# Decay exponents of a chunked scan on VectorE, from broadcast rows of cumulated sums

## The chip, the cores and the metric

The kernel runs on one core of a Trainium2 chip. The metric is the time of one execution in microseconds (us) on the device. Engines are named as in the profile: PE (TensorE, with PEld for its weight loads), DVE (VectorE), ACT (ScalarE), POOL (GpSimd) and SP (the engine that issues all DMAs here).

## What is computed

The input x has 128 tokens of 512 features. Three blocks follow each other, each adding to the residual: a cross attention over 2048 context rows, a Mamba-2 mixer, and a mixture of eight experts with the top two taken. The change lies in the mixer, whose core is

```python
A = -jnp.arange(1, H + 1, dtype=jnp.float32)
dt = jnp.clip(jax.nn.softplus(dt + dt_bias), DT_MIN, DT_MAX)
dA = jnp.swapaxes(dtc, 2, 3) * A[None, None, :, None]
cs = jnp.cumsum(dA, axis=-1)
seg = cs[..., :, None] - cs[..., None, :]
Lmat = jnp.where(tri, jnp.exp(seg), 0.0)
scores = jnp.einsum('bclhn,bcshn->bchls', Cc, Bc) * Lmat
Ydiag = jnp.einsum('bchls,bcshp->bclhp', scores, xdt)
```

There are 128 heads in 8 groups of 16, and one chunk of 128 tokens. So each head needs a 128 x 128 matrix of decays exp(cs[l] - cs[s]), which is masked and multiplied with a score matrix that its group shares. The difference is held at or below zero before the exponential, since only the masked half counts.

## The kernel before, in words

The program is written engine by engine, with semaphores by hand; each engine takes its instructions in the order in which its function stands. Attention takes the first 150 us of the profile, the mixer runs from there to about 365 us, the experts fill the rest.

The mixer first projects B and C (`project`, line 1188), and makes dt, dA and the cumulated sums of all heads (a matmul with a triangle, line 1196). `cs_parts` (line 780) splits these sums on DVE into three bf16 parts, SP stores them to DRAM, and for every group `stack_cs` (line 341) loads them as 48 rows of a stationary operand `csl` and 3 rows of a moving operand `csr`. One bf16 matmul per four heads then gives the differences in PSUM (`segments`, line 1225, four of 512 columns in a group, banks 4 and 5). ACT takes them out with Relu of the negative (`clamps`, line 560) into `em`, and makes the exponential (`decays`, line 571); DVE multiplies with the masked scores (line 884).

A loop over the 8 groups (`group` in each engine's function; groups 0, 1 and 7 are written out, 2 to 6 are a loop) does the following, where the first half of a group's step finishes the group before:

- PE: x projection (`project(wx)`, 64 matmuls), segments 0 and 1, the output projection of the group before (`out_proj`, line 1200, three passes of 8 matmuls, with segments 2 and 3 ahead of the third pass), four transposes of x, the first half of the gate projection (`gates`), the sum of squares of the group before (`sum_over_partitions`, line 1223), four transposes, the second half of the gates, and 16 pairs of products of decays with x (line 1281), called y below.
- DVE: `gated` (lines 813, 816), the low part of an operand (`operand_low`, line 830), the two halves of a convolution with four taps (`conv`, line 776, 12 instructions each), `sum_squares` (line 823), x times dt (`times_dt`, line 861), the four products on `em` (line 884), x times dt of the second half, and two small ones. In group 7 `expert_low` (line 845) stands ahead of the products on `em`.
- ACT: the high part of the operand (line 557), the first taps (`take`, line 525), the square (line 544), clamps 0 and 1, the two SiLU of the convolution (line 530), clamps 2 and 3, a table load and four exponentials, another table load, SiLU of the two halves of the gates in PSUM (line 605) and four copies of the output weights (`weights_high`, line 549).
- POOL: the low parts of the output weights (`weights_low`, line 431, four instructions a group; the last two of a group wait until DVE's `operand_low` is done), x times D (`skip_term`, line 426), which waits for the SiLU of the second half, and small ones.
- SP: three loads of 2 MB a group (wx, wo, wg), each when its buffer comes free, and the two small loads of `stack_cs` between wo and wg.

The sum of squares has to be there when PE comes to it between the two halves of the gates, and y waits for all four products on `em` and both halves of x times dt.

## Time and profile before

| | us |
|---|---|
| median of 3 runs | 401.26 (400.78 to 403.62) |
| the profiled execution's own time | 399.59 |
| its span from the first to the last instruction | 397.8 |

The profile is one execution. Its span lies 1.8 us below its own time, and that time is 1.7 us below the median of the runs. In the timeline a row merges equal instructions that follow each other: start, time from the first start to the last end, engine, line, operation, tiles, count, and in brackets the idle time before it with what ended it.

### The profile page before, as it was taken

What the parts mean: (1) busy time and instruction counts of PE and PEld (TensorE: products, weight loads), DVE (VectorE), ACT (ScalarE), POOL (GpSimd) and SP (SyncE); (2) the same over time, 40 slices, a digit from 0 to 9 for tenths busy, and PEclk for the clock granted to TensorE, in tenths of its full rate; (3) what the DMA queues carried; (4) which work ended last, traced back from release to release, by engine and by line L of the source; (5) the groups of instructions that cost most, each with busy time, mean ns of one, the idle gap of its engine ahead of it and who ended that gap; (6) DMA issues with size and microseconds to landing.
All of it is one profiled execution on the core that took longest, in us unless ns stands there. A gap on an engine that the chain in (4) does not pass through costs nothing.

```text
span 397.8 us, 7889 instructions
## 1 busy us (share of the span) xinstructions
PE 384.5 (97%) x2704; PEld 277.0 (70%) x2704; DVE 284.6 (72%) x588; ACT 280.2 (70%) x491; POOL 105.4 (27%) x76
## 2 busy tenths in 40 slices
PE   7999999999999999999999999999999999999996
PEld 2668522222222238998999898998989999886686
DVE  1658687887887135996874868677595875977995
ACT  1240587777877733668987888798787978989822
POOL 1600100000000000003735646264553735741000
PEclk9999999999999999999999999999999999999999
DMA  8813499874440000696596776858767696190000
GB/s 288 351 31 58 76 368 330 273 251 139 130 139 0 1 2 0 222 339 241 203 354 250 237 281 234 309 211 315 294 234 248 217 367 231 37 386 0 2 0 26
DMA packets 12156, 76.30 MB, mean 192 GB/s; under 512 B 3832, under 2 KB 5240, under 8 KB 7144
## 3 DMA queue, kind: packets, MB, share of 16 engines
q1 hardware_dynamic: 12136, 76.04, 54.0%
q8 instruction: 12, 0.20, 0.2%
q14 instruction: 8, 0.07, 0.1%
HBM read 71.74 MB, written 0.36 MB: 181 GB/s over the span
## 4 chain that ended last, share of the span: by engine, by line
PE 84%; DVE 6%; DMA 3%; issue 2%; ACT 2%; SPq 2%; POOL 0%; ACTq 0%; POOLq 0%
PE ps L1188 31%; PE ps L1216 11%; PE ps L1046 7%; PE ps L1323 5%; PE ps L1012 5%; PE ps L1035 5%; PE ps L1281 4%; PE ps L1000 4%; PE ps L967 3%; DMA arena_a<-in_ctx 2%; PE ps L1230 2%; PE ps L1267 2%; SPq L289 2%; DVE small L688 2%; DMA arena_b<-arena_b 1%
## 5 line engine op out<-in xcount | busy, mean ns | idle before, releaser
L688 DVE TENSOR_REDUCE small<-ps 128x1 f32<-128x1024 f32 x64 | 76.6, 1222 | 17.8 <-PE ps L1012 15.8
L431 POOL TENSOR_TENSOR wo_low<-wo,wo_high 128x1024 fp32r<-128x1024 f32 x30 | 70.9, 2385 | 37.1 <-ACT wo_high L549 21.6
L501 ACT ACTIVATE arena_a<-ps 128x512 f32<-128x512 f32 x128 | 68.7, 601 | 16.3 <-PE ps L1035 15.3
L1188 PE MATMUL ps<-xT,wg 128*128 128x128 f32 x576 | 67.1, 275 | 0.0
L1188 PEld LDWEIGHTS ps<-xT,wg 128*128 128x128 f32 x576 | 65.7, 192 | 0.0
L1188 PE MATMUL ps<-xT,wx 128*128 128x128 f32 x512 | 59.2, 277 | 0.0
L1188 PEld LDWEIGHTS ps<-xT,wx 128*128 128x128 f32 x512 | 57.8, 192 | 1.2 <-issue 1.2
L776 DVE SCALAR_TENSOR_TENSOR arena_b<-ps,cpar,arena_b 128x127 f32<-128x127 f32 (+2 forms) x168 | 44.3, 340 | 2.8 <-ACT arena_b L525 2.3
L1035 PE MATMUL ps<-arena_b 98*128 98x512 bf16 x128 | 40.7, 382 | 2.4 <-ACT arena_b L483 0.7
L549 ACT ACTIVATE wo_high<-wo 128x1024 fp32r<-128x1024 f32 x32 | 31.9, 1044 | 14.4 <-DMA wo<-in_wout 14.4
L1035 PEld LDWEIGHTS ps<-arena_b 98*128 98x128 bf16 x128 | 11.9, 96 | 43.2 <-ACT arena_a L501 29.3
L1012 PE MATMUL ps<-arena_b 96*128 96x512 bf16 x128 | 38.1, 380 | 0.5 <-DMA arena_b<-arena_b 0.5
L1046 PE MATMUL ps<-arena_a,arena_b 128*32 128x512 f32 x256 | 35.2, 604 | 0.0
L426 POOL TENSOR_TENSOR arena_b<-arena_b,par 128x1024 f32<-128x1024 f32 x8 | 15.3, 1913 | 50.2 <-ACT arena_b L530 50.2
L404 POOL COPY arena_b<-bc 128x256 f32<-128x256 f32 x8 | 3.1, 400 | 88.5 <-PE ps L1046 61.1
L884 DVE TENSOR_TENSOR arena_b<-arena_b 128x512 f32<-128x512 f32 x32 | 20.0, 686 | 9.0 <-ACT arena_b L575 9.0
L830 DVE SCALAR_TENSOR_TENSOR yw_low<-arena_b,cpar,yw_high 128x128 fp32r<-128x128 f32 x64 | 18.4, 347 | 9.6 <-ACT yw_high L557 9.5
L813 DVE TENSOR_TENSOR arena_b<-ps,arena_b 128x512 f32<-128x512 f32 x16 | 11.0, 688 | 18.1 <-ACT ps L605 18.1
L525 ACT ACTIVATE arena_b<-ps,cpar 128x128 f32<-128x128 f32 x56 | 20.8, 453 | 0.0
L776 DVE SCALAR_TENSOR_TENSOR arena_b<-ps,par,arena_b 128x127 f32<-128x127 f32 (+2 forms) x72 | 19.0, 340 | 2.0 <-ACT arena_b L525 1.9
L1012 PEld LDWEIGHTS ps<-arena_b 96*128 96x128 bf16 x128 | 11.5, 98 | 11.8 <-issue 5.8
L557 ACT ACTIVATE yw_high<-arena_b,cpar 128x128 fp32r<-128x128 f32 x64 | 19.5, 387 | 0.0
(161 smaller groups left out, 595.5 us busy)
## 6 DMA issues: line engine op xcount, KB each, us to landing
wx<-in_wx SPq DMA_DIRECT2D x8, 2048.0 KB, 7.7
wg<-in_wg SPq DMA_DIRECT2D x8, 2048.0 KB, 7.8
wo<-in_wout SPq DMA_DIRECT2D x8, 2048.0 KB, 7.7
we<-in_we SPq DMA_DIRECT2D x8, 1024.0 KB, 9.8
arena_a<-in_ctx SPq DMA_DIRECT2D x3, 1024.0 KB, 12.1
arena_b<-arena_b SPq DMA_DIRECT2D x42, 64.0 KB, 2.4
wg<-in_wbc SPq DMA_DIRECT2D x1, 2048.0 KB, 12.0
wo<-in_wbc SPq DMA_DIRECT2D x1, 2048.0 KB, 9.5
```

The lines of the kernel that those rows point to most:

```text
L431: pool.tensor_tensor(wo_l[:, 2 * q:2 * q + 2], wo_v[:, 2 * q:2 * q + 2], wo_h[:, 2 * q:2 * q + 2], ALU.subtract).then_inc(wol_ready, 1)
L501: act.activation(pb[:, b % 8], ps[:, score_bank(s, b), :], ACT.Exp, scale=SCALE).then_inc(probs, 1)
L525: act.activation(xs[:, HB * h + b], ps[:, banks + h, P * b:P * b + P], ACT.Identity, scale=cp[:, HB * h + b, 3:4], bias=cp[:, HB * h + b, ...
L549: act.activation(wo_h[:, 2 * q:2 * q + 2], wo_v[:, 2 * q:2 * q + 2], ACT.Copy).then_inc(woh_ready, 1)
L688: dve.tensor_reduce(mx[:, c:c + 1], ps[:, 2 * (c % 2):2 * (c % 2) + 2, :], AX.XY, ALU.max).then_inc(row_maxed, 1)
L776: dve.scalar_tensor_tensor(xs[:, b, late:], ps[:, banks + h, P * j:P * j + P - late], cp[:, b, k:k + 1], xs[:, b, late:], ALU.mult, ALU.ad ...
L884: dve.tensor_tensor(em[:, c], em[:, c], cbm[:, bass.ds(g, 1)].to_broadcast([P, 4, P]), ALU.mult).then_inc(em_ready, 1)
L1012: last = pe.matmul(ps[:, 2 * (c % 2) + j, :], kq[0:KROWS, s, KCOLS + P * r:KCOLS + P * r + P], kq[0:KROWS, s, at:at + 512], start=True, st ...
L1035: pe.matmul(ps[:, score_bank(s, b), :], kq[0:KROWS + MROWS, s, P * b:P * b + P], kq[0:KROWS + MROWS, s, KCOLS:], start=True, stop=True).th ...
L1046: last = pe.matmul(ps[32 * j:32 * j + 32, 6, :], vw[:, s, 4 * grp + j], pb[:, (4 * grp + j) % 8], start=grp == 0, stop=grp == 3, tile_posi ...
L1188: last = pe.matmul(ps[:, banks + b // HB, P * (b % HB):P * (b % HB) + P], w[:, b, k], xT[:, k], start=k == 0, stop=k == KC - 1)
L1216: last = pe.matmul(ps[:, 6, :], (yw_l if n == 1 else yw_h)[:, b], (wo_l if n == 2 else wo_h)[:, b], start=n == 0 and b == 0, stop=n == 2 a ...
```

## The change

- The cumulated sums are kept in fp32. DVE copies them from PSUM once (`csrow`, heads by tokens); PE transposes them once, and DVE copies the result to `cscol` (tokens by heads). SP stores `csrow` to DRAM, and for each group one DMA spreads the group's 16 rows (8 KB) to all 128 partitions (`csd`, 1 MB written).
- `decay_exponents` on DVE: for each head one `tensor_scalar` of 128 x 128 fp32, from SBUF to SBUF, takes the row minus this partition's column value and the minimum with zero. There are 16 in a group, between the two halves of the convolution.
- The four `segments` matmuls of a group and the four `clamps` on ACT are gone, and with them `cs_parts`, the constants in `csl` and `csr` and their loads. ACT's exponential reads `em` without a sign; the SiLU of the second half of the convolution now stands behind the exponentials.
- SP loads the next group's rows when the exponents of this group are done. PE's wait for `u_done` (the PSUM banks of y) moves from ahead of the segments to ahead of y.
- The warming matmuls read another constant tile.

```diff
-        csl = sb("csl", [P, P], BF16)
-        csr = sb("csr", [P, GH * P], BF16)
+        cscol = sb("cscol", [P, P])
...
-            def stack_cs(g):
-                sp.dma_start(csl[CPARTS:CPARTS + GH * CPARTS, :],
-                             d["cs"][bass.ds(g * GH, GH)].rearrange("h c n -> (h c) n")).then_inc(ld_cs, 16)
-                sp.dma_start(csr[0:CPARTS, :].rearrange("c (h n) -> c h n", h=GH),
-                             d["cs"][bass.ds(g * GH, GH)].rearrange("h c n -> c h n")).then_inc(ld_cs, 16)
-            sp.wait_ge(cs_step, 4)
-            sp.dma_start(d["cs"], csparts).then_inc(cs_stored, 16)
+            def load_cs(g):
+                sp.dma_start(csd_s, d["cs"][bass.ds(g, 1)].to_broadcast([P, GH * P])).then_inc(ld_cs, 16)
+            sp.wait_ge(cs_step, 1)
+            sp.dma_start(d["cs"].rearrange("g (h n) -> (g h) n", h=GH), csrow).then_inc(cs_stored, 16)
             sp.wait_ge(cs_stored, 16)
-            sp.wait_ge(ld_csconst, 32)
-            stack_cs(0)
+            load_cs(0)
...
                 if not last:
-                    sp.wait_ge(seg_psum, g * 4 + 4)
-                    stack_cs(g + 1)
+                    sp.wait_ge(clamped, g * 4 + 4)
+                    load_cs(g + 1)
                     sp.wait_ge(gate_psum, g * 2 + 2)
...
             def decays(g):
                 for c in range(4):
                     act.wait_ge(clamped, g * 4 + c + 1)
-                    act.activation(em[:, c], em[:, c], ACT.Exp, scale=-1.0).then_inc(decay_done, 1)
+                    act.activation(em[:, c], em[:, c], ACT.Exp).then_inc(decay_done, 1)
...
                     take(g + 2, 1, 0, cpar)
-                    clamps(g, (0, 1))
-                else:
-                    clamps(g, range(4), first=True)
                 if last:
                     act.wait_ge(ld_we, 16 * (NE - SLOTS))
                     expert_high(0)
-                for h in range(2):
-                    silu(g + 2, h, xs)
-                if not first:
-                    clamps(g, (2, 3))
+                silu(g + 2, 0, xs)
                 decays(g)
+                silu(g + 2, 1, xs)
...
-            cs_parts()
+            dve.wait_ge(cs_psum, 1)
+            dve.tensor_copy(csrow, ps[:, 7, P:2 * P]).then_inc(cs_step, 1)
             for h in range(2):
                 conv(1, h, par_v[:, 1], banks=2)
+            dve.wait_ge(cst_psum, 1)
+            dve.tensor_copy(cscol[:], ps[:, 4, 0:P]).then_inc(cs_step, 1)
+
+            def decay_exponents(g, first=False):
+                dve.wait_ge(ld_cs, g * 16 + 16)
+                if first:
+                    dve.wait_ge(cs_stored, 16)
+                for c in range(4):
+                    for j in range(4):
+                        last = dve.tensor_scalar(em[:, c, j], csd[:, c, j], cscol[:, bass.ds(g * GH + (4 * c + j), 1)],
+                                                 0.0, ALU.subtract, ALU.min)
+                    last.then_inc(clamped, 1)
...
                     conv(2, 0, par_v[:, 2])
                     masked_cb()
+                    dve.wait_ge(cs_step, 2)
+                    decay_exponents(g, first=True)
                     conv(2, 1, par_v[:, 2])
                     dve.wait_ge(cb_ready, 2)
                 else:
-                    for h in range(2):
-                        conv(g + 2, h, cpar)
+                    conv(g + 2, 0, cpar)
+                    decay_exponents(g)
+                    conv(g + 2, 1, cpar)
                     sum_squares(g - 1, first=second)
...
-                    pe.matmul(ps[:, bank, :], identb[:], csr[:, 0:512], start=True, stop=True)
+                    pe.matmul(ps[:, bank, :], identb[:], steady, start=True, stop=True)
...
             project(wc_v, 2, proj_psum)
+            pe.wait_ge(cs_step, 1)
+            pe.transpose(ps[:, 4, 0:P], csrow, ident).then_inc(cst_psum, 1)
...
                 if first:
-                    pe.wait_ge(ld_cs, 32)
-                    segments(g, (0, 1))
                     pe.wait_ge(silu_done, 4)
...
-                    segments(g, (2, 3))
                     gates(g, first=True, halves=(0,))
                 else:
-                    pe.wait_ge(u_done, g * 2)
-                    pe.wait_ge(ld_cs, g * 32 + 32)
-                    segments(g, (0, 1))
-                    out_proj(g - 1, first=second, between=g)
+                    out_proj(g - 1, first=second)
...
                 pe.wait_ge(em_ready, g * 4 + 4)
                 pe.wait_ge(xdt_ready, g * 2 + 2)
+                if not first:
+                    pe.wait_ge(u_done, g * 2)
```

The change writes code in another order on DVE and ACT. DVE in group 1, from the low part of the operand to x times dt of the second half. Before:

```order
L830 SCALAR_TENSOR_TENSOR yw_low<-arena_b,cpar,yw_high 128x128 x8
L776 SCALAR_TENSOR_TENSOR arena_b<-ps,cpar,arena_b 128x127 x4
L776 SCALAR_TENSOR_TENSOR arena_b<-ps,cpar,arena_b 128x126 x4
L776 SCALAR_TENSOR_TENSOR arena_b<-ps,cpar,arena_b 128x125 x4
L776 SCALAR_TENSOR_TENSOR arena_b<-ps,cpar,arena_b 128x127 x4
L776 SCALAR_TENSOR_TENSOR arena_b<-ps,cpar,arena_b 128x126 x4
L776 SCALAR_TENSOR_TENSOR arena_b<-ps,cpar,arena_b 128x125 x4
L823 TENSOR_REDUCE sqs<-arena_b 128x128
L861 TENSOR_TENSOR arena_b<-ps,dt 128x512
L884 TENSOR_TENSOR arena_b<-arena_b 128x512 x4
L861 TENSOR_TENSOR arena_b<-ps,dt 128x512
```

The same place on DVE in the changed kernel (its lines are 743 to 864 of that file):

```order
L807 SCALAR_TENSOR_TENSOR yw_low<-arena_b,cpar,yw_high 128x128 x8
L750 SCALAR_TENSOR_TENSOR arena_b<-ps,cpar,arena_b 128x127 x4
L750 SCALAR_TENSOR_TENSOR arena_b<-ps,cpar,arena_b 128x126 x4
L750 SCALAR_TENSOR_TENSOR arena_b<-ps,cpar,arena_b 128x125 x4
L770 TENSOR_SCALAR arena_b<-arena_b,cscol 128x128 x16
L750 SCALAR_TENSOR_TENSOR arena_b<-ps,cpar,arena_b 128x127 x4
L750 SCALAR_TENSOR_TENSOR arena_b<-ps,cpar,arena_b 128x126 x4
L750 SCALAR_TENSOR_TENSOR arena_b<-ps,cpar,arena_b 128x125 x4
L800 TENSOR_REDUCE sqs<-arena_b 128x128
L838 TENSOR_TENSOR arena_b<-ps,dt 128x512
L864 TENSOR_TENSOR arena_b<-arena_b 128x512 x4
L838 TENSOR_TENSOR arena_b<-ps,dt 128x512
```

The 16 new instructions (`arena_b` holds `em` and `csd`) stand ahead of the convolution's second half, and so ahead of the sum of squares and all that follows. ACT in group 0, from the clamps to the weights' high parts. Before:

```order
L568 ACTIVATE arena_b<-ps 128x512 x4
L530 ACTIVATE arena_b<-arena_b 128x512 x2
L575 ACT_TABLE_LOAD
L575 ACTIVATE arena_b<-arena_b 128x512 x4
L605 ACT_TABLE_LOAD
L605 ACTIVATE ps<-ps 128x512
```

The same place on ACT in the changed kernel:

```order
L520 ACTIVATE arena_b<-arena_b 128x512
L554 ACT_TABLE_LOAD
L554 ACTIVATE arena_b<-arena_b 128x512 x4
L520 ACT_TABLE_LOAD
L520 ACTIVATE arena_b<-arena_b 128x512
L579 ACTIVATE ps<-ps 128x512
```

The four clamps are gone, the exponentials stand between the two SiLU of the convolution, and the number of table loads is the same.

## Rows read from the trace of the kernel before

**Rows 1.** The page, part 1: busy time, share and count of each engine.
```profile
PE 384.5 (97%) x2704; PEld 277.0 (70%) x2704; DVE 284.6 (72%) x588; ACT 280.2 (70%) x491; POOL 105.4 (27%) x76
```

**Rows 2.** The chain that ended last, group 3 to 4: start, us, what.
```profile
267.81 0.43 PE ps L1230 x2
...
271.90 0.45 PE ps L1230 x2
```

**Rows 3.** Timeline of group 3 to 4, several engines.
```profile
258.50 1.97 PE L1281 MATMUL ps<-arena_b 128*64 128x128 f32 x32
259.21 0.58 ACT L605 ACTIVATE ps<-ps 128x512 f32<-128x512 f32 x1
...
266.33 4.75 POOL L431 TENSOR_TENSOR wo_low<-wo,wo_high 128x1024 fp32r<-128x1024 f32 x2 [2.25 <-DVE yw_low L830]
266.41 6.48 DVE L776 SCALAR_TENSOR_TENSOR arena_b<-ps,cpar,arena_b 128x127 f32<-128x127 f32 x24 [0.24 <-ACT arena_b L525]
...
272.80 1.21 DVE L823 TENSOR_REDUCE sqs<-arena_b 128x128 f32<-128x1024 f32 x1
...
273.75 1.91 POOL L426 TENSOR_TENSOR arena_b<-arena_b,par 128x1024 f32<-128x1024 f32 x1 [2.67 <-ACT arena_b L530]
...
276.63 2.50 DVE L884 TENSOR_TENSOR arena_b<-arena_b 128x512 f32<-128x512 f32 x4 [1.17 <-ACT arena_b L575]
...
278.03 0.28 PE L1223 MATMUL ps<-small,sqs 128*128 128x1 f32 x2
...
279.05 0.68 DVE L861 TENSOR_TENSOR arena_b<-ps,dt 128x512 f32<-128x512 f32 x1
...
282.31 1.97 PE L1281 MATMUL ps<-arena_b 128*64 128x128 f32 x32
```

**Rows 4.** Groups of instructions on DVE, shapes apart: busy us, mean ns, idle before.
```profile
L776 DVE SCALAR_TENSOR_TENSOR arena_b<-ps,cpar,arena_b 128x127 f32<-128x127 f32 x56 | 15.7, 344 | 2.8 <-ACT arena_b L525 2.3
...
L748 DVE SCALAR_TENSOR_TENSOR arena_b<-arena_b 128x128 f32<-128x128 f32 x1 | 0.3, 293 | 0.0
...
L763 DVE TENSOR_SCALAR dt<-dt 128x128 f32<-128x128 f32 x1 | 0.2, 227 | 0.0
```

**Rows 5.** Timelines where DVE and POOL overlap, and where they don't.
```profile
10.14 6.48 POOL L401 MEMSET arena_b<- 128x768 f32 x4
...
11.34 1.65 DVE L664 CAST identb<-cst 128x128 bf16<-128x128 f32 x1 [0.18 <-DMA cst<-in_cst]
...
165.90 0.23 DVE L787 CAST arena_b<-arena_b 128x128 bf16<-128x128 f32 x1
...
345.16 1.91 POOL L426 TENSOR_TENSOR arena_b<-arena_b,par 128x1024 f32<-128x1024 f32 x1 [2.68 <-ACT arena_b L530]
...
346.70 2.62 DVE L845 TENSOR_TENSOR we_low<-we,we_high_x 128x1024 fp32r<-128x1024 f32 x2
...
368.96 2.35 DVE L845 TENSOR_TENSOR we_low<-we,we_high_x 128x1024 fp32r<-128x1024 f32 x2
```

**Rows 6.** Timeline of group 0, DVE and PE.
```profile
177.37 0.69 DVE L800 TENSOR_TENSOR arena_b<-ps,cst 128x512 f32<-128x512 f32 x1 [0.20 <-PE ps L1253]
...
187.06 1.97 PE L1281 MATMUL ps<-arena_b 128*64 128x128 f32 x32 [0.91 <-DVE arena_b L861]
```

**Rows 7.** Timeline of group 7 and behind it, PE.
```profile
353.75 1.97 PE L1281 MATMUL ps<-arena_b 128*64 128x128 f32 x32
...
364.81 0.28 PE L1223 MATMUL ps<-small,sqs 128*128 128x1 f32 x2
```

**Rows 8.** DMA issues: count, KB each, median us from issue to landing.
```profile
wo<-in_wout SPq DMA_DIRECT2D x8, 2048.0 KB, 7.7
...
dtb<-in_dtb SPq DMA_DIRECT2D x1, 64.0 KB, 2.8
```

**Rows 9.** Stretches behind the last matmul: PE, PEld, DVE, ACT, POOL busy, PEclk, DMA, GB/s.
```profile
394.70:397.10 2.40, 0.00 (x1) 0.00 (x0) 0.43 (x1) 0.47 (x1) 0.00 (x0) 1.00 0.32 109
397.10:397.80 0.70, 0.00 (x0) 0.00 (x0) 0.00 (x0) 0.00 (x0) 0.00 (x0) 0.58 0.00 0
```

More of the change, by code:

```diff
@@ L61 @@
 TAPS = 4
-PADW = P + TAPS - 1
 GROUP = GB * P
@@ L65 @@
 DT_MIN, DT_MAX = 0.001, 100.0
-CPARTS = 3
 NE = 8
@@ L198, in build @@
         otok = wq_s[:, 1024:1024 + DM]
-        (_, xs_s, xdt_s, em_s, _, xd_s, yg_s, yw_s, cb_s) = carve(
-            B, [GB * PADW, 1024, 1024, 2048, 1024, 1024, 1024, 1024, 1024])
+        (xs_s, xdt_s, em_s, xd_s, yg_s, yw_s, cb_s, csd_s) = carve(
+            B, [1024, 1024, 2048, 1024, 1024, 1024, 1024, 2048])
         xs = xs_s.rearrange("p (b n) -> p b n", b=GB)
@@ L212, in build @@
         z, nz, ez, ez1, lnz, dz, rz = (em_s[:, n * P:(n + 1) * P] for n in range(7))
-        csres = em_s[:, 7 * P:8 * P]
-        csparts = em_s[:, 8 * P:8 * P + CPARTS * P // 2].bitcast(BF16).rearrange("p (c n) -> p c n", c=CPARTS)
-        re_ = B[:, GB * PADW:GB * PADW + 4 * DM].rearrange("p (b n) -> p b n", b=4)
+        csrow = em_s[:, 7 * P:8 * P]
+        csd = csd_s.rearrange("p (c h n) -> p c h n", c=4, h=4)
+        re_ = B[:, 0:4 * DM].rearrange("p (b n) -> p b n", b=4)
         cmp1 = yg_s[:, 0:64].rearrange("p (e j) -> p e j", e=NE)
@@ L558, in operand_high @@
                     last.then_inc(ywh_ready, 1)
-            def clamps(g, cs, first=False):
-                if first:
-                    act.wait_ge(cs_stored, 16)
-                else:
-                    act.wait_ge(y_psum, g * 2)
-                for c in cs:
-                    act.wait_ge(seg_psum, g * 4 + c + 1)
-                    act.activation(em[:, c], ps[:, 4 + c % 2, :].rearrange("p (h n) -> p h n", h=4),
-                                   ACT.Relu, scale=-1.0).then_inc(clamped, 1)
             def decays(g):
@@ L1198, in _, with out_proj @@
             project(wc_v, 2, proj_psum)
-            def out_proj(g, first=False, between=None, last_group=False):
+            pe.wait_ge(cs_step, 1)
+            pe.transpose(ps[:, 4, 0:P], csrow, ident).then_inc(cst_psum, 1)
+            def out_proj(g, first=False, last_group=False):
                 if not first:
@@ L1204, in out_proj @@
                 for n in range(3):
-                    if n == 2 and between is not None:
-                        segments(between, (2, 3))
                     for b in range(GB):
@@ L1223, in sum_over_partitions @@
                 pe.matmul(ps[:, 7, 0:1], sqs[:], ones1, start=True, stop=True).then_inc(ss_psum, 1)
-            def segments(g, cs):
-                for c in cs:
-                    if c >= 2:
-                        pe.wait_ge(clamped, g * 4 + c - 1)
-                    pe.matmul(ps[:, 4 + c % 2, :], csl[:], csr[:, 512 * c:512 * c + 512],
-                              start=True, stop=True).then_inc(seg_psum, 1)
             def gates(g, first=False, halves=(0, 1)):
@@ L1341 @@
     import numpy as np
-    from ml_dtypes import bfloat16 as bf16
     import concourse.bacc as bacc
@@ L1365 @@
     a["cst"] = cst
-    csl = np.zeros((P, P), bf16)
-    csl[:CPARTS] = 1
-    csr = np.zeros((P, GH, P), bf16)
-    for h in range(GH):
-        csr[CPARTS * (h + 1):CPARTS * (h + 2), h] = -1
-    a["csl"], a["csr"] = csl, csr.reshape(P, GH * P)
     a["x"] = np.asarray(x).reshape(P, DM)
@@ L1412 @@
         d[name] = nc.dram_tensor(f"in_{name}", v.shape, mybir.dt.from_np(v.dtype), kind="ExternalInput").ap()
-    d["cs"] = nc.dram_tensor("cs_parts", (P, CPARTS, P), BF16).ap()
+    d["cs"] = nc.dram_tensor("cs_rows", (NG, GH * P), F32).ap()
     d["out"] = nc.dram_tensor("out", (1, P, DM), F32, kind="ExternalOutput").ap().rearrange("a b c -> (a b) c")
```

20 lines of the change are left out of this document (4 added, 16 removed).

## The prediction

> **What bounds the kernel now.** I read the page's busy times first. PE is busy for 97% of the span, all others for 72% or less [rows 1], so the first guess is that only work taken from PE can shorten it. Then the chain of waits: through the eight groups of the mixer it runs along PE alone, and the four segments of a group cost 0.43 and 0.45 us of it [rows 2]. A group lasts 23.81 us, from the start of y at 258.50 to the next at 282.31 [rows 3]. Last I read the timeline of one group, since the change puts work on DVE, and the question is how much room DVE has ahead of what PE waits for. PE comes to the sum of squares at 278.03; DVE had it ready at 272.80 + 1.21 = 274.01. That is 4.0 us of room, and it goes down to 3.1 us when PE comes 0.88 us earlier. No row shows PE waiting there now.
>
> **The change, part by part.** All times are of one profiled execution of 399.59 us (span 397.8); the median of the runs is 401.26. I work out a difference and add it to the median.
>
> *PE.* Per group 0.88 us go. PE alone would then need 23.81 - 0.88 = 22.93 us for a group. The one transpose and DVE's two copies of the cumulated sums cost PE 0.2 us once, in group 0, and DVE nothing: three of the four instructions of `cs_parts` go.
>
> *ACT.* The clamps go. The table loads stay two a group. ACT is not the last to be waited for in the stretch where they stood, so I count nothing.
>
> *DVE: one exponent.* The nearest row is a `tensor_scalar` of 128x128 fp32 from SBUF to SBUF: 227 ns. It has constants only. What a value per partition adds is read from one operation with and without it: 344 against 293 ns, so 51 ns, together 278 ns [rows 4]. Instructions that wait for nothing overlap: the 24 of the convolution take 6.48 us, so one starts every 270 ns though each lasts 344 [rows 3, 4]. With the same 74 ns of overlap an exponent costs 204 ns, and 16 of them 3.27 us. Bounds: 153 ns (the value per partition free: 2.4 us) and 278 ns (no overlap, say because of the register that is set ahead of each in the loop: 4.4 us). I take 204; the convolution's instructions in the loop have such a register instruction too.
>
> *DVE against POOL.* This is the step on which the sign hangs. A cast of 128x128 from SBUF to SBUF took 1.65 us while POOL filled tiles, and 0.23 us when POOL was idle [rows 5]. The exponents are of the same kind (one SBUF input, SBUF output, 227 ns where an operation with two inputs needs 293), and in each group from 1 on they meet POOL: its last two `weights_low` start with the convolution and run from 266.33 to 271.08, while the convolution's first half ends at 266.41 + 3.24 = 269.65 [rows 3]. So the first exponent waits 1.43 us. Bounds: 0 and 1.43; by the cast's row I take 1.43. The Trainium skill, "SBUF — State Buffer", section "Who interferes with whom", says that VectorE and GpSimd share one pair of ports, that a `tensor_scalar` in its two-port mode needs it, and that whichever instruction begins first keeps it to its end. By that rule the wait is the whole 1.43 us and the trace agrees; if it did not hold for POOL's subtraction, the rival A below would follow.
>
> *DVE's way through a group.* From ACT's SiLU of the second gate half (259.21) to the convolution: 7.20 us. First half 3.24, wait 1.43, exponents 3.27, second half 3.15, sum of squares 1.21 and a tenth for the semaphore, then PE from the sum to y 282.31 - 278.03 = 4.28 [rows 3]. Sum 23.88. Ahead of it lies the time from the gates' end to that SiLU: 0.71 us now, because ACT has a copy ahead of it that waits for the load of wo, 7.7 us after its issue [rows 8]. That load is issued at the end of the output projection; with PE waiting behind it, it lands earlier against y. Between 0.05 and 0.71, I take 0.2. So a group takes 24.1 us instead of 23.8: the 0.88 us are given back and 0.3 more. What is late next is the sum of squares, and behind it on DVE x times dt and the four products; PE waits for them all.
>
> *The products on em.* They wait for exponentials now (1.17 us idle ahead of them); in the change these are done early, so the products could begin 1.9 us after the sum of squares began. But POOL's `skip_term` runs from 0.95 to 2.86 us after that point [rows 3], and an operation with two SBUF inputs lost 0.27 us to it in group 7 (2.62 for the pair against 2.35) [rows 5]. If the products wait to its end: 2.8 + 2.42 + 0.68 = 5.9 us, where PE is ready after 1.31 + 4.28 = 5.6. So y is 0 to 0.3 us late, and since ACT goes on from the gates' end, this is not added up from group to group.
>
> *Group 0.* The masked scores end at 178.06 [rows 6]; less 0.43 for the segments and plus 0.2 for the transpose, with a wait of DVE's own, 177.9. Exponents 3.27 (POOL is idle), convolution 3.15, SiLU 0.7, transposes and gates 4.2: y at 189.2 instead of 187.06, so +2.1.
>
> *Group 7.* `expert_low` (2.35 us) stands ahead of the products. Then: 2.8 + 2.35 + 2.42 + 0.68 + 0.1 = 8.4 us against PE's 5.6, so this step is 0.3 + 2.8 = 3.1 us longer. Behind it y to the last sum of squares takes 11.06 us now [rows 7]; part of this is ACT working off its copies after the gates, which is done while PE waits for y. That gives back between 0 and 2.8; I take 1.1.
>
> *DMA.* Each group writes 1 MB more, between wo and wg. A load of 2 MB lands after 7.7 us, and 128 copies of one row of 512 bytes landed after 2.8 [rows 8]. The rows are needed a group later, some 20 us, so this is hidden; it costs only if the queue is full (rival C). The constants' loads go, beside attention, where nothing waits for them.
>
> *Clock.* In group 0 PE waits some 4 us for the SiLU of the second half (from the first transposes to 185). Behind the last matmul the granted clock was still 1.00 over 2.4 us and 0.58 in the next 0.7 [rows 9], so it can fall to 1.2 GHz in such a wait. The 4.2 us behind it would then take up to twice as long. Between 0 and 4.2; the row at full clock over a wait of 2.4 us is the nearer one, so I take 0.8.
>
> **The sum:** 2.1 + 6 x 0.3 + 3.1 - 1.1 + 0.8 = +6.7 us: 406.3 by the profiled execution, 408.0 by the median.
>
> **The rivals.**
>
> A, not slower: the exponents don't wait for POOL. DVE's way is then 24.1 - 1.43 = 22.7, less than PE's 22.93, and PE sets the pace, but the load of wo still holds ACT back in some groups: 23.2, so 6 x -0.6. Group 0 costs 2.1, group 7 some 0.7, the end gives back 0.8, clock 0.8: -0.8 us, 400.5. For it: the fills are writes, POOL's subtraction is not a fill. Against it: the cast ran seven times as long. It decides from a wait below some 0.3 us.
>
> B: the exponents run 278 ns apart (the register, or no overlap). 16 x 0.074 = 1.2 us a group, eight times: +9.5, so 417.5. Against it: the convolution's spacing in the loop. It includes the case that a value per partition costs more than 51 ns.
>
> C: 128 reads of one 8 KB row are slow. If this load takes 10 us, wg and wx come late and SP's queue sets the group: some 4 us in each of seven, 436. Against it: the 512 bytes that landed in 2.8 us.
>
> D: the clock falls in the short waits of every group as well: 8 x 1 us, 416. No wait of about 1 us shows that now.
>
> **How the numbers follow.** A measurement of this kernel can tell about 1%, or 4 us, from no change: faster is below 397.2, slower above 405.3. The forecast's case has 0.58, its own range is 403 to 412 (0.46 slower, 0.12 within 1%). A has 0.20 (0.14 within 1%, 0.06 faster, where the wo load holds back less than I took). B has 0.14, C 0.05, D 0.03, all slower. So faster 0.06, same 0.26, slower 0.68. The range reaches down into A and up to between the forecast and B: 400.5 to 415.0; what is left out is C, most of the fast side of A and the upper part of B, D.
>
> **What would show it.** In the changed profile: 16 `tensor_scalar` a group, 0.20 us apart, the first one long (some 1.7 us) in groups 1 to 7 and short in group 0; PE idle for about 1 us ahead of the sum of squares, released by DVE's reduce; y starts 24.1 us apart; PE idle 4 us in group 0 and 2 to 3 us ahead of y in group 7, released by DVE's products; the load of the rows landing within 5 us. The prediction is wrong if the first exponent is as short as the others, if PE never waits for the reduce, or if PE waits for a load.

## The result and the profile after

The changed kernel takes 408.22 us (median of 4 runs, 407.6 to 408.6), the kernel before 401.20 beside it (4 runs, 400.78 to 403.62): a ratio of 1.0165, 95% interval 1.0124 to 1.0205. That is 7.0 us slower; 408.0 was forecast. The profiled execution took 407.6 us with a span of 405.8, against 399.59 and 397.8 before, so it lies 8.0 us above its partner.

The page, parts 1 and 4 (its head), of the changed kernel:

```profile
PE 382.8 (94%) x2670; PEld 277.3 (68%) x2673; DVE 328.2 (81%) x714; ACT 268.6 (66%) x459; POOL 109.6 (27%) x76
...
PE 51%; DVE 26%; issue 8%; ACT 7%; DMA 4%; DVEq 1%; SPq 0%; ACTq 0%; POOL 0%; POOLq 0%
```

Against [rows 1], PE has given up little of its work and DVE has taken on 43.6 us. A quarter of the chain is DVE's now (6% before), where PE alone had been followed through the groups. What PE waits for in the mixer (its waits from 180 to 375 us: us in total, times, longest):

```profile
PE ps L1204 <- DVE sqs L800: 4.4, 7, 0.7
PE ps L1234 <- ACT arena_b L520: 3.6, 1, 3.6
PE ps L1250 <- DVE arena_b L838: 3.3, 6, 2.3
```

The first is the sum of squares, late in seven groups; the second the SiLU in group 0; the third y, above all in group 7. None of these stood in the groups before, but for 0.9 us ahead of the first y [rows 6]. The same group as in [rows 3], in the timeline (start, us, engine, line):

```profile
262.37 1.97 PE L1250 MATMUL ps<-arena_b 128*64 128x128 f32 x32 [0.19 <-DVE arena_b L838]
...
269.68 3.17 DVE L750 SCALAR_TENSOR_TENSOR arena_b<-ps,cpar,arena_b 128x127 f32<-128x127 f32 x12
269.85 4.74 POOL L421 TENSOR_TENSOR wo_low<-wo,wo_high 128x1024 fp32r<-128x1024 f32 x2 [2.15 <-DVE yw_low L807]
...
272.76 4.86 DVE L770 TENSOR_SCALAR arena_b<-arena_b,cscol 128x128 f32<-128x128 f32 x16
...
280.61 1.21 DVE L800 TENSOR_REDUCE sqs<-arena_b 128x128 f32<-128x1024 f32 x1
...
281.56 1.92 POOL L416 TENSOR_TENSOR arena_b<-arena_b,par 128x1024 f32<-128x1024 f32 x1 [6.97 <-ACT arena_b L520]
...
281.88 0.38 PE L1204 MATMUL ps<-small,sqs 128*128 128x1 f32 x2 [0.73 <-DVE sqs L800]
...
282.34 3.53 DVE L864 TENSOR_TENSOR arena_b<-arena_b 128x512 f32<-128x512 f32 x4
...
286.52 1.97 PE L1250 MATMUL ps<-arena_b 128*64 128x128 f32 x32 [0.19 <-DVE arena_b L838]
```

From y to y it is 286.52 - 262.37 = 24.15 us; before, 23.81. The 16 exponents take 4.86 us here and only 3.22 in group 0, where POOL is idle. The instructions of that line (shortest, median and longest, in ns) say where the 1.64 us are:

```profile
L770 DVE TENSOR_SCALAR arena_b<-arena_b,cscol x128: 270/276/1916, 177.6 to 349.7; 128x128 f32<-128x128 f32 x128
```

One in each group from 1 on is long, 1.91 us in this one, where the median is 0.28. The exponents begin at 272.76, and 272.76 + 1.91 = 274.67 lies just behind the end of POOL's pair: 269.85 + 4.74 = 274.59.

Group 0 (timeline, then three stretches with the granted clock behind POOL's column; 1.00 is 2.4 GHz, 0.50 is 1.2):

```profile
177.64 3.22 DVE L770 TENSOR_SCALAR arena_b<-arena_b,cscol 128x128 f32<-128x128 f32 x16
...
184.65 1.11 PE L1234 MATMUL ps<-cst,arena_b 128*128 128x128 f32 x4 [3.64 <-ACT arena_b L520]
185.56 4.88 PE L1169 MATMUL ps<-xT,wg 128*128 128x128 f32 x32
...
190.37 1.97 PE L1250 MATMUL ps<-arena_b 128*64 128x128 f32 x32
```

```profile
180.00:184.00 4.00, 1.01 (x10) 0.77 (x8) 4.00 (x18) 2.58 (x4) 0.00 (x0) 1.00 0.99 426
184.00:188.00 4.00, 3.35 (x16) 3.35 (x17) 3.54 (x6) 2.05 (x3) 3.26 (x1) 0.57 0.73 305
...
361.00:364.00 3.00, 2.74 (x32) 2.47 (x34) 2.27 (x5) 1.28 (x3) 2.91 (x3) 0.67 0.11 46
```

Behind the wait of 3.64 us most of the stretch runs at 1.2 GHz: the second gate half takes 4.88 us where it took 3.74. The same happens behind the wait in group 7 (third stretch), where y takes 2.74 us in place of 1.97:

```profile
354.68 3.26 DVE L822 TENSOR_TENSOR we_low<-we,we_high_x 128x1024 fp32r<-128x1024 f32 x2
...
357.86 2.48 DVE L864 TENSOR_TENSOR arena_b<-arena_b 128x512 f32<-128x512 f32 x4
...
361.00 2.74 PE L1250 MATMUL ps<-arena_b 128*64 128x128 f32 x32 [2.34 <-DVE arena_b L838]
...
372.84 0.28 PE L1204 MATMUL ps<-small,sqs 128*128 128x1 f32 x2
```

**Where the 8.0 us went**, by the starts of y (of group 0 by the distance from PE's first projection behind the attention, 153.29 before and 153.28 after, since what lies ahead of it differs by up to 2 us between executions). Group 0: 37.09 us to y against 33.77, +3.3. Groups 1 to 6: 23.73, 24.11, 24.16, 24.15, 24.13 and 24.15, together +1.6. Group 7: 26.20, +2.4. From there to the last sum of squares: 11.84 against 11.06, +0.8. Together 8.1.

### The profile page after: what moved, and what is told of

Same layout as the page of the kernel before. It is cut to its first block, busy times and chain, and to the rows that moved or that the text cites. A ratio compares the mean times of both kernels' runs of the same rounds, so it can differ in the third digit from the quotient of the medians.

```text
span 405.8 us, 7971 instructions
## 1 busy us (share of the span) xinstructions
PE 382.8 (94%) x2670; PEld 277.3 (68%) x2673; DVE 328.2 (81%) x714; ACT 268.6 (66%) x459; POOL 109.6 (27%) x76
## 4 chain that ended last, share of the span: by engine, by line
PE 51%; DVE 26%; issue 8%; ACT 7%; DMA 4%; DVEq 1%; SPq 0%; ACTq 0%; POOL 0%; POOLq 0%
PE ps L1169 12%; DVE arena_b L750 8%; PE ps L1028 8%; DVE arena_b L770 6%; PE ps L994 6%; PE ps L1292 5%; PE ps L1017 5%; PE ps L1197 3%; PE ps L949 3%; ACT wo_high L539 2%; DVE small L662 2%; PE ps L982 2%; PE ps L1250 2%; DMA arena_a<-in_ctx 2%; DVE yw_low L807 2%
## 5 line engine op out<-in xcount | busy, mean ns | idle before, releaser
L1169 PE MATMUL ps<-xT,wg 128*128 128x128 f32 x576 | 68.2, 278 | 0.0
L1169 PEld LDWEIGHTS ps<-xT,wg 128*128 128x128 f32 x576 | 66.9, 195 | 0.0
L1017 PEld LDWEIGHTS ps<-arena_b 98*128 98x128 bf16 x128 | 11.9, 96 | 43.6 <-ACT arena_a L491 29.8
L416 POOL TENSOR_TENSOR arena_b<-arena_b,par 128x1024 f32<-128x1024 f32 x8 | 17.4, 2172 | 82.8 <-ACT arena_b L520 82.8
L770 DVE TENSOR_SCALAR arena_b<-arena_b,cscol 128x128 f32<-128x128 f32 x128 | 36.6, 361 | 0.0
L864 DVE TENSOR_TENSOR arena_b<-arena_b 128x512 f32<-128x512 f32 x32 | 26.0, 870 | 0.0
L807 DVE SCALAR_TENSOR_TENSOR yw_low<-arena_b,cpar,yw_high 128x128 fp32r<-128x128 f32 x64 | 22.2, 414 | 3.0 <-ACT yw_high L547 3.0
L554 ACT ACTIVATE arena_b<-arena_b 128x512 f32<-128x512 f32 x32 | 19.9, 630 | 4.2 <-DVE arena_b L770 3.8
```

The costliest lines, as they stand in the source:

```text
L770: last = dve.tensor_scalar(em[:, c, j], csd[:, c, j], cscol[:, bass.ds(g * GH + (4 * c + j), 1)], 0.0, ALU.subtract, ALU.min)
L807: last = dve.scalar_tensor_tensor(yw_l[:, b], yg[:, b], cpar[:, b, 6:7], yw_h[:, b], ALU.mult, ALU.subtract)
L864: dve.tensor_tensor(em[:, c], em[:, c], cbm[:, bass.ds(g, 1)].to_broadcast([P, 4, P]), ALU.mult).then_inc(em_ready, 1)
L1017: pe.matmul(ps[:, score_bank(s, b), :], kq[0:KROWS + MROWS, s, P * b:P * b + P], kq[0:KROWS + MROWS, s, KCOLS:], start=True, stop=True).th ...
L1169: last = pe.matmul(ps[:, banks + b // HB, P * (b % HB):P * (b % HB) + P], w[:, b, k], xT[:, k], start=k == 0, stop=k == KC - 1)
```

## The experiments

In all of them the steps from y to y are read as above; every time stands beside runs of the kernel before on the same chip. Medians of single variants spread over several us, so the mechanisms are read from the profiles, and the times only where they are apart by more than their intervals.

**1. Does the first exponent wait for POOL? The reduce in its place.**

```
                     conv(g + 2, 0, cpar)
+                    sum_squares(g - 1, first=second)
                     decay_exponents(g)
                     conv(g + 2, 1, cpar)
-                    sum_squares(g - 1, first=second)
```

> In groups 1 to 7 the sum of squares is moved ahead of the exponents on DVE, into the time in which the first exponent stood beside POOL's last subtraction. Theory (the first exponent waits for that subtraction to end; 1.66 us of it against 0.20 for the others): the reduce of 1.21 us fills the wait, the first exponent shrinks to about 0.45 us, the group goes from 24.14 us to 23.0 to 23.3 (PE's own 22.93 and little more), the time to 401 to 402 us. Rival 1 (the first exponent is long by itself: the change of form on DVE, the landed rows, the register): it stays at 1.6 us, the group at 24.1, the time at 408. Rival 2 (the reduce has to wait for POOL too): the reduce becomes some 2.6 us, the first exponent 0.2, the time stays at 408.

Measured: 404.18 us (401.49 to 408.53), ratio 1.0064 (1.0028 to 1.0099). Timeline of the same group:

```profile
270.45 4.77 POOL L421 TENSOR_TENSOR wo_low<-wo,wo_high 128x1024 fp32r<-128x1024 f32 x2 [2.24 <-DVE yw_low L807]
...
273.62 1.21 DVE L800 TENSOR_REDUCE sqs<-arena_b 128x128 f32<-128x1024 f32 x1
...
274.74 3.52 DVE L770 TENSOR_SCALAR arena_b<-arena_b,cscol 128x128 f32<-128x128 f32 x16
```

The exponents fall from 4.86 to 3.52 us and the reduce costs 1.21 beside POOL as it does alone. Both rivals are out. The Trainium skill, "SBUF — State Buffer", section "Who interferes with whom", says that on this chip `tensor_reduce` never contends with GpSimd; this run agrees. The time came only part of the way: the groups took 22.92, 23.67, 23.29, 24.34, 23.14 and 25.57 us, where 23.0 to 23.3 was expected. What is late there is the load of wo. ScalarE's first copy of wo waits for it and stands ahead of the SiLU of the second gate half. Three of these copies, and below them group 7:

```profile
262.37 1.06 ACT L539 ACTIVATE wo_high<-wo 128x1024 fp32r<-128x1024 f32 x1 [4.23 <-DMA wo<-in_wout]
...
285.15 1.06 ACT L539 ACTIVATE wo_high<-wo 128x1024 fp32r<-128x1024 f32 x1 [2.67 <-DMA wo<-in_wout]
...
311.09 1.06 ACT L539 ACTIVATE wo_high<-wo 128x1024 fp32r<-128x1024 f32 x1 [5.46 <-DMA wo<-in_wout]
```

```profile
353.64 2.35 DVE L822 TENSOR_TENSOR we_low<-we,we_high_x 128x1024 fp32r<-128x1024 f32 x2
...
353.86 6.30 POOL L416 TENSOR_TENSOR arena_b<-arena_b,par 128x1024 f32<-128x1024 f32 x1 [6.85 <-ACT arena_b L520]
...
360.88 0.75 DVE L832 SCALAR_TENSOR_TENSOR res<-ps,small,res 128x512 f32<-128x512 f32 x1 [1.82 <-POOL small L426]
```

y starts at 261.87, 286.21 and 309.35 there, so the copies begin 0.50 us behind y, 1.06 ahead of it and 1.74 behind it, and the steps to the next y are 24.34, 23.14 and 25.57 us. In the four groups whose copy begins later than 0.6 us ahead of y, the step is 23.82 to 23.84 us plus that lateness.

Group 7 shows a second cost. POOL's skip term (1.92 us in the changed kernel) begins 0.22 us behind DVE's `expert_low` and takes 6.30 us: it ends 1.8 us behind the four products that follow on DVE, which end at 358.39. DVE then waits 1.82 us for POOL (0.67 in the changed kernel), and from y to the last sum of squares it is 11.92 us, with the granted clock at 1.00 all through.

**2. The same with less work for POOL.**

```
+                n = 2 if q < 2 else 1
+                cols = slice(0, DM if q < 2 else 32)
-                pool.tensor_tensor(wo_l[:, 2 * q:2 * q + 2], wo_v[:, 2 * q:2 * q + 2],
-                                   wo_h[:, 2 * q:2 * q + 2], ALU.subtract).then_inc(wol_ready, 1)
+                pool.tensor_tensor(wo_l[:, 2 * q:2 * q + n, cols], wo_v[:, 2 * q:2 * q + n, cols],
+                                   wo_h[:, 2 * q:2 * q + n, cols], ALU.subtract).then_inc(wol_ready, 1)
...
-                                         (wo_l if n == 2 else wo_h)[:, b],
+                                         (wo_l[:, b % 4] if n == 2 else wo_h[:, b]),
```

> POOL's third and fourth subtraction of a group are cut to 32 columns of one of their two rows, and PE reads the first half of the low weights twice in their place, so the output projection's low part is wrong; nothing else is changed. Theory (wait for POOL): the first exponent is 0.2 to 0.3 us in all groups, the group goes from 24.14 to 23.0 to 23.3 us, the time to 401 to 402 us. Rival (the first exponent is long by itself): it stays at 1.66 us and the time at 408.

Measured: 404.56 us (401.68 to 406.13), ratio 1.0059 (1.0016 to 1.0102).

```profile
271.28 0.47 POOL L423 TENSOR_TENSOR wo_low<-wo,wo_high 128x32 fp32r<-128x32 f32 x2 [2.25 <-DVE yw_low L809]
...
274.45 3.22 DVE L772 TENSOR_SCALAR arena_b<-arena_b,cscol 128x128 f32<-128x128 f32 x16
```

With POOL's pair down to 0.47 us the exponents take 3.21 to 3.22 us in all eight groups, with none above 0.29. So the long first exponent is POOL's doing, and nothing else's. The groups took 22.91, 25.09, 22.92, 23.58, 22.92 and 23.07: half of them run at PE's own pace, one is 2.2 us late. What is late there is the load of wo again: ScalarE's copy began 1.70 us behind y. Group 7 has the long skip term, too (6.32 us), and 11.91 us to the last sum of squares.

**3. A form with two inputs.**

```
-                        last = dve.tensor_scalar(em[:, c, j], csd[:, c, j], cscol[:, bass.ds(g * GH + (4 * c + j), 1)],
-                                                 0.0, ALU.subtract, ALU.min)
+                        last = dve.scalar_tensor_tensor(em[:, c, j], csd[:, c, j],
+                                                        cscol[:, bass.ds(g * GH + (4 * c + j), 1)], tri,
+                                                        ALU.subtract, ALU.min)
```

> The exponents take their minimum with the 128x128 mask tile in place of the constant 0, so each has two inputs. Measured apart, the convolution's operations of that form start every 0.264 us, so 16 take 4.2 to 4.7 us in place of 3.2. If only the one-input form has to wait for POOL: no long first exponent, 4.2 to 4.7 us against 4.86 now, the group 23.6 to 24.1 us, the time 404 to 408. If the two-input form waits as well: 5.7 to 6.1 us, the group 25.0 to 25.4, the time 414 to 417.

Measured: 419.28 us (418.74 to 420.31), ratio 1.0447 (1.0366 to 1.0528). Group 0 and group 1:

```profile
178.29 4.28 DVE L770 SCALAR_TENSOR_TENSOR arena_b<-arena_b,cscol,cst 128x128 f32<-128x128 f32 x16
...
203.70 5.57 DVE L770 SCALAR_TENSOR_TENSOR arena_b<-arena_b,cscol,cst 128x128 f32<-128x128 f32 x16
```

4.28 us where POOL is idle, 5.50 to 5.91 beside it: the form with two SBUF inputs waits as well, which settles the second branch; the groups alternate between 24.8 to 25.0 and 26.5 to 26.6 us, on the mean worse than its 25.0 to 25.4. The convolution, whose first input is in PSUM and only the second in SBUF, takes 3.17 us a half beside POOL and 3.15 without. The same section of the Trainium skill has it so: an instruction with two SBUF inputs contends with a GpSimd instruction that reads SBUF, one with at most one SBUF input outside the two-port modes does not.

**4. The two places outside the steady groups.** First DVE's order alone: in group 0 the exponents go behind the convolution's second half, in group 7 `expert_low(0)` behind the products.

```
-                    decay_exponents(g, first=True)
                     conv(2, 1, par_v[:, 2])
+                    decay_exponents(g, first=True)
...
-                if last:
-                    expert_low(0)
                 for c in range(4):
...
                 times_dt(g, (1,))
+                if last:
+                    expert_low(0)
```

> Order of DVE in two groups only: in group 0 the exponents stand behind the second half of the convolution, in group 7 the expert's low part stands behind the products. Theory (these two places cost 3.3 and 2.4 us of the +8.0 us of the profiled span): y of group 0 starts at about 187.5 in place of 190.4, since PE no longer waits 3.6 us and its clock stays up; the step to group 7's y goes from 26.2 to about 24.2 us; groups 1 to 6 stay at 24.1; the time is 403 us (402 to 405). Rival 1: the products on em, now late in group 0, hold y at 190 all the same, and only group 7 gains: 406. Rival 2: what group 7 gains is lost again behind it, since the expert's low part is then waited for: 405.

Measured: 410.81 us (408.53 to 413.84), ratio 1.0251 (1.0153 to 1.0350). Group 7's step fell to 23.94 us as expected, but 13.01 us lay behind it in place of 11.84, so by these numbers half was lost again (rival 2). In fact all of it was: the 11.84 holds a fall of the clock, and where the clock stayed behind the same wait (experiment 3 and the next run) it is 10.75. The step gained 26.20 - 23.94 = 2.26 us, and 13.01 - 10.75 = 2.26 us came back. Group 0 got worse, 39.26 us to y in place of 37.09, and neither theory nor rival had that:

```profile
187.42 1.11 PE L1234 MATMUL ps<-cst,arena_b 128*128 128x128 f32 x4 [5.58 <-ACT arena_b L520]
```

PE still waits for ScalarE's SiLU of the second half. On ScalarE that SiLU stands behind the exponentials, and these had become late. I had left ScalarE's order out. So the next run moved both:

```
                 silu(g + 2, 0, xs)
+                if first:
+                    silu(g + 2, 1, xs)
                 decays(g)
-                silu(g + 2, 1, xs)
+                if not first:
+                    silu(g + 2, 1, xs)
...
-                    decay_exponents(g, first=True)
                     conv(2, 1, par_v[:, 2])
+                    decay_exponents(g, first=True)
```

> Group 0 alone, with what the run with the other order left out: DVE takes the exponents behind the convolution's second half, and ScalarE the SiLU of the second half ahead of the exponentials (in that run ScalarE's order was not changed, the SiLU stood behind exponentials that had become late, and PE waited 5.58 us). Theory: PE's wait ahead of the second transposes goes from 3.64 to under 1 us, its clock stays up, and y is then held by the products, at some 35.5 us after the start of the first projection (before 33.8, changed kernel 37.1): the time is 406.6 (405.5 to 407.5). Rival (POOL's skip term now runs beside the exponents and holds them as its subtractions do): y no earlier than 37 us after that start, the time 408.

Measured: 410.36 us (409.28 to 411.44), ratio 1.0189 (1.0130 to 1.0247).

```profile
181.69 5.00 DVE L773 TENSOR_SCALAR arena_b<-arena_b,cscol 128x128 f32<-128x128 f32 x16
...
182.57 2.02 POOL L416 TENSOR_TENSOR arena_b<-arena_b,par 128x1024 f32<-128x1024 f32 x1 [31.13 <-ACT arena_b L520]
...
190.44 3.05 PE L1253 MATMUL ps<-arena_b 128*64 128x128 f32 x32 [3.72 <-DVE arena_b L841]
```

The wait ahead of the second transposes shrank to 0.51 us, but the SiLU also set POOL's skip term free, and now the exponents of group 0 are 5.00 us: they meet POOL there, too. PE waits 3.72 us for DVE ahead of y, and the clock falls behind that wait. y stands at 36.19 us, between theory and rival. The mechanism is the rival's. The time, 406.6 in theory, is no better than the changed kernel's: groups 1 and 2 took 24.52 and 25.97 us, and in the second the copy of wo began 1.17 us behind y.

**5. The load of the rows, and the load of wo.** First the changed kernel with 64 KB in place of the 1 MB, then the same in the variant of experiment 1.

```
-                    load_cs(g + 1)
+                    sp.dma_start(csd_s[:, 0:P], d["cs"][bass.ds(g + 1, 1), 0:P].to_broadcast([P, P])).then_inc(ld_cs, 16)
```

> The loads of the spread rows for groups 1 to 7 bring 64 KB in place of 1 MB (the first head's row only; the other heads keep the rows of group 0, so the decays of groups 1 to 7 are wrong). Theory (the load is hidden, as the prediction costed it): the group stays at 24.1 us, the time at 408 (407 to 409). Rival (the 1 MB takes bandwidth from the load of wo that is issued 0.6 us ahead of it, so that ScalarE's copies of wo, and all behind them, come late): ScalarE's wait for wo shrinks from 3.2 us by 1 us or more, the group goes to 23.5 or less, the time to 404 or less.

Measured: 406.76 us (406.23 to 409.0), ratio 1.0109 (1.0046 to 1.0172), not told apart from the changed kernel's. Groups 3 to 6 took 24.13 to 24.16 us, as with the 1 MB; group 2 took 24.76 (24.11 with the 1 MB), its copy of wo late in spite of the small load. ScalarE waited for wo 23.3 us in all, 23.0 with the 1 MB. The load is hidden in the changed kernel. Of its landing the pages say (KB each, median us; all eight loads of the changed kernel, then in this run group 0's load and the seven small ones):

```profile
arena_b<-cs_rows SPq DMA_DIRECT2D x8, 1024.0 KB, 9.5
...
arena_b<-cs_rows SPq DMA_DIRECT2D x1, 1024.0 KB, 4.2
...
arena_b<-cs_rows SPq DMA_DIRECT2D x7, 64.0 KB, 7.3
```

1 MB with no load issued just ahead of it lands after 4.2 us; 64 KB behind the 2 MB of wo on the same queue need 7.3. The 9.5 us that 1 MB takes in the changed kernel's groups are mostly the load ahead of it.

> The run with the reduce moved ahead of the exponents, and in it the small load of the rows as well (64 KB in place of 1 MB for groups 1 to 7; their decays are wrong). With the reduce moved alone the groups took 22.92, 23.67, 23.29, 24.34, 23.14, 25.57 and 24.13 us. Theory (what holds the odd groups up is the load of wo, which lands late beside the 1 MB): groups 1 to 6 take 22.9 to 23.1 us each, the time is 404.2 - 5 = 399 us (398 to 401). Rival (the odd groups are late for another reason, such as SiLU behind the exponentials on ScalarE): they stay between 23.3 and 25.6, the time at 403 to 405.

Measured: 403.25 us (400.63 to 406.62), ratio 1.0027 (0.9988 to 1.0065). In the profiled execution groups 1 to 6 took 22.91, 23.47, 23.15, 23.35, 23.14 and 23.21 us, far steadier than in experiment 1, and its span was 398.8. The medians of the two runs, though, lie within their intervals of each other. So the groups are late with the 1 MB and hardly without it in one execution each, and what it costs on the median stays open.

**6. The clock in group 0.**

```
                 for h in range(2):
+                    if first and h == 1:
+                        keep_warm(13, 5)
                     pe.wait_ge(silu_done, g * 2 + h + 5)
```

> In group 0, 13 filler matmuls (about 3.3 us) run on PE in the wait of 3.64 us ahead of the second transposes, into a bank that nobody reads; nothing else is changed. Theory (the granted clock falls because PE stands still, and costs 1.4 us of the 5.72 us from the second transposes to y): the second transposes take 0.66 in place of 1.11 us, the second gate half 3.74 in place of 4.88, y comes 1.4 us earlier against the gates' first half, the time is 406.8 (406 to 407.5). Rival (the matmuls are slow for another reason, or y is held by DVE's products): y comes no earlier, the time stays at 408.

Measured: 406.76 us (405.67 to 408.75), ratio 1.0131 (1.0095 to 1.0167). Timeline, and the stretch of the run with the small rows for comparison:

```profile
181.49 2.75 PE L933 MATMUL ps<-cst,identb 128*128 128x512 bf16 x12
...
185.57 3.74 PE L1169 MATMUL ps<-xT,wg 128*128 128x128 f32 x32
```

```profile
184.00:188.00 4.00, 3.75 (x34) 3.76 (x35) 3.13 (x6) 1.65 (x3) 3.67 (x1) 1.00 0.07 22
```

With the fillers the second gate half takes 3.74 us and y comes after 35.54 us, 1.55 earlier. The time isn't told apart from the changed kernel's. But the run with the small rows, without fillers and with the same wait of 3.64 us, kept 2.4 GHz as well (the stretch above) and had y after 35.53. Of the five profiles whose group 0 is that of the changed kernel, without fillers, four lost the clock in it (37.09 to 37.17 us) and one did not; of the four with fillers none did (35.53 or 35.54). So the fall costs 1.56 us and the fillers prevent it, but it doesn't come in every execution.

**7. A version that beats both?** Three edits together: the reduce first (experiment 1), the fillers (experiment 6), and `expert_low(0)` in two halves where DVE stands still, with `expert_low(1)` behind the transposed copy.

```
-                if last:
-                    expert_low(0)
...
             sum_squares(NG - 1)
+            expert_low(0, (0,))
...
             layer_norm(2)
-            expert_low(1)
+            expert_low(0, (1,))
...
             take_transposed(2, 6)
+            expert_low(1)
```

> Three edits together, meant to beat both kernels: the reduce ahead of the exponents (in place of most of the wait for POOL), fillers on PE in group 0's wait, and in group 7 the expert's low part taken from ahead of the products and put in two halves where DVE stands still (behind the last reduce, and behind the layer norm). From the runs so far: 404.2 with the reduce alone, less 0 to 1.4 for the clock, less 1.0 to 2.4 for group 7: 401.5 (400 to 403), so no difference from before that can be told. Rival (what group 7 gains is lost behind it, as in the run with the order alone, where 1.2 of the 2.3 us came back): 402 to 404.

Measured: 400.01 us (398.77 to 403.94), ratio 0.9985 (0.9957 to 1.0012): no different from before. Group 7's step is 23.06 us and 11.01 lie behind it, so nothing came back. Groups 1 to 6: 22.94, 24.71, 23.13, 24.22, 23.15, 24.03, every second one late. Two attempts at that. In the first, ScalarE's first copy of wo goes behind the SiLU of both gate halves:

```
-                    if h == 0:
-                        weights_high(g, (0,))
-                weights_high(g, (1, 2, 3))
+                weights_high(g, (0, 1, 2, 3))
```

> The same three edits, and on ScalarE the first copy of wo stands behind the SiLU of both gate halves, so that SiLU no longer waits for the load of wo. If the late load of wo is what holds up the odd groups once DVE no longer waits for POOL: groups 1 to 6 take 22.9 to 23.2 us, 2 to 3 us less in all than with the three edits alone, the time is 399 us (397.5 to 400.5). Rival 1 (it only moves the wait: the copies are later, POOL's first subtractions then meet yw_low on DVE): groups at 23.3 to 24, no gain over the three edits. Rival 2 (the odd groups come from the loads being late as such, with PE waiting for the output projection's weights): the same, and PE waits for wo_high or wo_low.

Measured: 406.04 us (405.26 to 406.83), ratio 1.0121 (1.0103 to 1.0140). The groups are even, and all late: 24.23 to 24.33 us.

```profile
263.46 3.89 ACT L539 ACTIVATE wo_high<-wo 128x1024 fp32r<-128x1024 f32 x4
...
267.25 2.44 ACT L547 ACTIVATE yw_high<-arena_b,cpar 128x128 fp32r<-128x128 f32 x8
```

Four copies now stand between the SiLU and `operand_high`, which starts 4.39 us after y's start (262.86 in this run) against 3.18 in the changed kernel, and DVE's way behind it begins as much later: rival 1, only dearer. In the second attempt SP issues the rows behind wg:

```
-                    sp.wait_ge(clamped, g * 4 + 4)
-                    load_cs(g + 1)
                     sp.wait_ge(gate_psum, g * 2 + 2)
                     sp.dma_start(wg[:], d["wg"][bass.ds(g + 1, 1)].rearrange("o p b k f -> (o p) b k f")
                                  ).then_inc(ld_wg, 16)
+                    sp.wait_ge(clamped, g * 4 + 4)
+                    load_cs(g + 1)
```

> The three edits (reduce ahead of the exponents, fillers in group 0's wait, the expert's low part in two halves), and on SP's queue the load of the spread rows stands behind that of wg in place of ahead of it. With the three edits alone the groups took 22.94, 24.71, 23.13, 24.22, 23.15 and 24.03 us, and ScalarE waited for wo, whose load is issued just ahead of the rows. Theory (the 1 MB of the rows beside wo is what makes every second group late; the small load had shown 23.2): the rows land within 10.5 us, ahead of the exponents 12.8 us behind, groups 1 to 6 take 22.9 to 23.3 us, the time is 397.5 us (396 to 399). Rival 1 (the rows now land behind the exponents' start, or hold up wg): DVE waits for the rows or PE for wg, groups of 24 us and more, 402 or more. Rival 2 (the alternation has another cause): the groups stay, 400.

Measured: 400.11 us (398.26 to 402.95), ratio 0.9987 (0.9954 to 1.0020). Groups 1 to 6: 23.74, 23.84, 23.15, 24.51, 23.15, 23.22. ScalarE's copies still wait for wo by turns:

```profile
259.90 1.06 ACT L539 ACTIVATE wo_high<-wo 128x1024 fp32r<-128x1024 f32 x1 [4.37 <-DMA wo<-in_wout]
281.64 1.06 ACT L539 ACTIVATE wo_high<-wo 128x1024 fp32r<-128x1024 f32 x1 [1.62 <-DMA wo<-in_wout]
```

The first begins 0.66 us behind y (259.24), and the step is 24.51 us; the second begins 2.11 ahead of y (283.75), and the step is 23.15. With the three edits alone it was the same: the copies began 0.20 to 0.87 us behind y ahead of the three late steps, and 1.49 and 1.92 ahead of it between them. So it is rival 2 for the most part. At PE's own pace of 22.9 us the load of wo, issued at the end of one output projection, is what comes late next. An earlier issue wasn't tried: the low weights are written over the loaded ones, and PE reads them until that projection ends.

## Why the prediction was right

The time, the sign and the mechanism on which the sign hung came as forecast; several terms were mis-sized, one of them with the wrong sign. One marker missed, the landing of the rows, and PE's wait ahead of the sum of squares was 0.35 to 0.73 us where about 1 was said.

- **PE, -0.88 us a group.** Right. Where DVE holds nobody up, a group takes 22.91 or 22.92 us (experiment 2, three of six); 22.93 was forecast.
- **The exponent, 204 ns apart, bounds 153 and 278.** Right: 3.22 / 16 = 201 ns, each 276 ns long.
- **The first exponent waits for POOL, 1.43 us.** Right in kind, shown by experiments 1 and 2 from two sides: 1.64 us in the steady groups, since POOL's pair now begins 0.17 us behind the convolution (269.85 against 269.68), where it began 0.08 ahead of it before [rows 3].
- **DVE's way, 24.1 us a group.** Right from group 2 on (24.11 to 24.16), though with small errors that cancel: in the group shown it is 7.31 us from y to the convolution (7.4 forecast) and 4.64 from the sum of squares to y (4.28 forecast). The first step was 23.73: there POOL's pair began 0.18 us ahead of the convolution, the long exponent took 1.56 us in place of 1.91, and y didn't wait.
- **The products on em, y 0 to 0.3 us late.** Right: 3.53 us beside the skip term, 2.48 without, and PE waits 0.19 us.
- **Group 0, +2.1, and the clock, +0.8.** Measured +1.76 with the clock kept and 1.56 more with it lost. The clock's term was too small by half; the wider bound of 4.2 held it.
- **Group 7, +3.1.** Measured +2.4: the cause is right (experiment 4: 23.94 us without it), `expert_low` took 3.26 us beside the skip term and the wait was 2.34.
- **The end gives back 1.1.** This step failed. The end became 0.8 us longer. The step took the wait of group 7 as time in which ScalarE catches up, and left out that the clock can fall behind that wait as behind group 0's: where the clock stayed behind the same wait of 2.34 us (experiment 3 and experiment 4's second kernel) the end took 10.75 us, so the give-back is 0.3 and the clock's fall 1.1.
- **The load of the rows hidden.** Right in effect (experiment 5). That it lands within 5 us was wrong: 9.5, behind the load of wo on the same queue; 4.2 with no load just ahead of it.

The terms of the sum missed by -0.34 (group 0), +0.76 (its clock), -0.25 (groups 1 to 6), -0.71 (group 7) and +1.88 us (the end), together +1.34: 8.0 us lost in the profiled execution where 6.7 were forecast. The medians differ by only 7.0, so that the median fell this close to 408.0 is partly luck.

Of the rivals, A's case was made on the chip in two ways (experiments 1 and 2), and its price was wrong: without the wait for POOL the time is 404.2 to 404.6, not 400.5. Groups 1 to 6 then take 23.8 and 23.4 us on the mean, where A had 23.2 for the late load of wo: the cause is A's, its size is not. The end, which A had 0.8 us shorter, is 0.9 us longer (11.92 and 11.91 us against 11.06), as POOL's skip term was held up there. B is out by the spacing. C's condition, a load of some 10 us, nearly came with 9.5, but nothing waited for it, and with 64 KB the groups took as long (experiment 5). D is out too: the granted clock stays at 1.00 from 200 to 358 us, over the waits of 0.35 to 0.73 us ahead of each sum of squares.

## What to carry to other kernels

Before work goes from TensorE to VectorE, lay it beside GpSimd's timeline: an instruction on VectorE that begins beside one on GpSimd can have to wait for that one's end (here 1.64 us of a pair of 4.74), and GpSimd can have to wait in turn; a reduce, or an operation with its first input in PSUM, took no longer in that place here (1.21 and 3.17 us). When an engine at 97% is relieved, work out what is late at its new pace; here it was VectorE's chain, and with that shortened a load that ScalarE had waited for all along, off the path. When an order is changed on one engine, go through every engine's queue for what now stands behind it.

## What was not expected of the hardware

With the same code in group 0 and the same wait of 3.64 us on TensorE, the granted clock stayed at 2.4 GHz behind it in one profiled execution and fell to 1.2 GHz in four others; behind a wait of 2.34 us in group 7 both were seen as well. A load of 64 KB took 7.3 us from issue to landing behind 2 MB on its queue, more than 1 MB with no load just ahead of it (4.2). GpSimd is held by VectorE in turn, and by more than one instruction: its skip term of 1.9 us took 3.97 in group 0 of the changed kernel, where the four products on VectorE had begun 0.29 us ahead of it, and 6.30 in group 7 of experiment 1, where two instructions of `expert_low` and the four products followed each other on VectorE. Beside the exponents, which have one input, it took 2.02 us (experiment 4's second kernel) though they had begun 0.88 us ahead of it.
